# Four attention heads scored from a 32-partition feature tile, and the key and value tiles moved in between the heads

## Chip, cores and metric

One Trainium2 chip, the same program on all 8 of its cores (four cores share one of the two batch elements: each computes its whole attention and keeps a quarter of the output columns). The metric is the device time of one execution on the slowest core, in microseconds (us).

## What is computed

The reference is one layer of three blocks on `x` (2 x 512 x 512). The change lies in the second, a causal self-attention with 16 heads of 32 features; the first (cross-attention over 8192 context rows) and the third (a soft mixture of 8 experts) stand around it.

```python
x = x + xattn(layernorm(x), ctx, ctx, lens, lens, W, b)

def attn(x, W_attn, W_proj):            # x: (B, T=512, 512), 16 heads of 32
    q, k, v = split(x @ W_attn, 3)
    att = einsum('bhqd,bhkd->bhqk', q, k) / sqrt(32)
    att = softmax(where(causal, att, -inf)) * decay_weight_matrix(T)
    y = einsum('bhqk,bhkd->bhqd', att, v)
    return y @ W_proj
x = x + attn(layernorm(x), W_attn, W_proj)
x = x + ffn(x, ...)
```

## The kernel before

Each engine has its program written out by hand, in order, and waits on semaphores. Every float32 product is made of three fp16 products: each operand is split into a high and a low half, and `product` (L1534 to L1538) multiplies high by high, high by low and low by high into one PSUM bank. ScalarE makes the high half (`hi_part` for weights, `qkv_high` out of PSUM), VectorE the low half (`lo_part`, `qkv_low`).

A weight matrix of 512 x 512 is a chunk: SyncE loads it into one of the buffers `raw`, ScalarE and VectorE split it into the two halves `w`. The chunks of this stage are `N_WQ`, `N_WK`, `N_WV` (queries, keys, values), `N_WP` (the projection behind the heads), then `N_EXP`, `N_EXP + 1`, ... (the experts).

The queries and keys are computed turned: feature tile f (128 features = heads 4f to 4f + 3, on partitions) by 512 tokens. A tile is 4 x 3 matmuls of 512 columns, or twice 4 x 3 of 256 columns where the token halves come apart. Value tiles have tokens on partitions. Before: `queries` makes the four query tiles, `keys_values` the four key tiles and value tiles 0 and 1; then the heads begin, with value tiles 2 and 3 behind the scores of heads 0 and 1.

To score a head in one matmul per query tile, the high and low halves of its 32 features are stacked on 128 partitions: `q_stack` holds (high, high, low, low), `k_stack` (high, low, high, low). [...] The heads run in the order 0, 4, 8, 12, 1, ..., which is the order in which the stacks come.

The loop over the heads: per head g TensorE does `score_head(g + 1)` (per query tile the scores and a bf16 matmul that adds the causal mask), `turn_head(g)` (10 transposes of the probabilities) and `head_out(g - 2)` (30 matmuls of 32 columns). VectorE does `head_minimum(g + 1)` (4 row minima from PSUM) and two `head_decay(g)` (L1231); every fourth head it also scales a finished group (`heads_keep`). ScalarE does `head_exponentials(g + 1)` (L722) and `head_high(g)` (L736); GpSimd the low half (L546). `turn_head(g)` waits for the exponentials of g and the decays of g - 1. [...] Behind the heads come `heads_keep(3)`, the transposes of `y` and the projection with `N_WP`.

Of the kernel before, what the change touches and what calls it, by code (L numbers as in the profile page):

```python
# [5 lines left out]
ALU = mybir.AluOpType  # L6
# [75 lines left out]
EXPERT_BUFFERS = [N_EXP % 2, 1 - N_EXP % 2, 2, 3]  # L82
# [21 lines left out]


# [14 lines left out]
def program(nc, x, x_own, ctx_stream, square_stream, first_stream, second_stream, lens, xattn_b, gamma,  # L120
            slot_gamma, slot_embeds, b1, b2, consts, out):
    with ExitStack() as ctx:
# [77 lines left out]
        qk = [[view(A, 4 * w + 2 * i, 2, F16, DC, NQ) for i in range(2)] for w in range(2)]  # L200
# [20 lines left out]
        nat = view(S, 20, 4, F32, QT, 512)  # L221
        snT = [view(S, 24 + 8 * i, 8, F16, DC, M) for i in range(2)]
# [22 lines left out]
        w += [[view(A, 8 + 4 * u + 2 * i, 2, F16, CT, 512) for i in range(2)] for u in range(2)]  # L245

# [67 lines left out]
        q_stacked = [sem(f"q_stacked{j}") for j in range(P // HD)]  # L314
        k_stacked = [sem(f"k_stacked{j}") for j in range(P // HD)]
# [66 lines left out]
        HEADS = [P // HD * c + j for j in range(P // HD) for c in range(DC)]  # L382
        STACKED = 16 * P // HD
        HEAD_PIECES = [slice(0, QT * P), slice(QT * P, NB)]

# [34 lines left out]
        def _(sp):  # L420
# [64 lines left out]
            for n in (N_WK, N_WV, N_WP):  # L485
                load(n)


            for s, (stack, done, parts) in enumerate(((q_stack, q_stacked, (0, 0, 1, 1)),
                                                      (k_stack, k_stacked, (0, 1, 0, 1)))):  # L490
                sp.wait_ge(qkv_lo, QT * (s + 1))
                for j in range(P // HD):
                    for g, part in enumerate(parts):
                        sp.dma_start(stack[HD * g:HD * (g + 1), DC * j:DC * (j + 1), :],  # L494
                                     qk[s][part][HD * j:HD * (j + 1), :, :]).then_inc(done[j], 16)
            load(N_EXP)
            load(N_EXP + 1)
# [61 lines left out]
        def _(act):  # L559
            def hi_part(n):  # L560

                u, before = chunk_buffer(n), chunk_before(n)
                act.wait_ge(raw_loaded[u], 16 * chunk_use(n))
                if before is not None:
# [3 lines left out]
                nc.scalar.activation(flat(w[u][0]), raw[u], ACT.Copy,  # L568
                                     scale=1.0 if n == N_WQ else UP).then_inc(split_hi, 1)
# [120 lines left out]
            turn_hi("sn", 6, snT[0])  # L690

            nc.scalar.activation(table[:, 1:2], exp_up[:, 0:1], ACT.Exp)

            def qkv_high(n, t, dst):
                act.wait_ge(products, products_after(n - 1) + t + 1)
                src = psum[:, 4 + t % 4, :]
# [4 lines left out]
            for s, n in enumerate((N_WQ, N_WK)):  # L701
                for f in range(DC):
                    qkv_high(n, f, qk[s][0][:, f, :])
                if n == N_WQ:
                    hi_part(N_WV)
            hi_part(N_WP)
            for t in range(2):
                qkv_high(N_WV, t, v_nat[0][:, :, t, :])
# [102 lines left out]
            def tokens_high(*tiles):  # L811
                for t in tiles:
                    act.wait_ge(z_rows, t + 1)
                    act.wait_ge(factor_ready, t // 2 + 1)
                    nc.scalar.activation(xn_nat[0][:, t, :], nat[:, t, :], ACT.Copy,
# [105 lines left out]
        def _(dve):  # L921
# [8 lines left out]
            def lo_part(n):  # L930
                u = chunk_buffer(n)
                dve.wait_ge(split_hi, n + 1)
                nc.vector.scalar_tensor_tensor(flat(w[u][1]), raw[u], UP, flat(w[u][0]),  # L933
# [270 lines left out]
            def qkv_low(s, t, dst, hi):  # L1204
                dve.wait_ge(qkv_hi, QT * s + t + 1)
                src = psum[:, 4 + t % 4, :]
                if s == 2:
                    src = src.rearrange("p (h d) -> p h d", h=H)
                nc.vector.scalar_tensor_tensor(dst, src, QKV_SCALE[N_WQ + s], hi, ALU.mult, ALU.subtract).then_inc(qkv_lo, 1)

            for s, n in enumerate((N_WQ, N_WK)):
                for f in range(DC):
                    qkv_low(s, f, *(qk[s][i][:, f, :] for i in (1, 0)))
                if n == N_WQ:
                    lo_part(N_WV)
            lo_part(N_WP)
            for t in range(2):
                qkv_low(2, t, *(v_nat[i][:, :, t, :] for i in (1, 0)))
# [20 lines left out]
            def heads_keep(i):  # L1239
# [4 lines left out]
                    y_nat.rearrange("p q (c j) d -> p q c j d", j=P // HD)[:, :, :, i, :],  # L1244
                    psum[:, 6 + i % 2, :].rearrange("p (q c d) -> p q c d", q=QT, c=KEPT), 1.0 / (UP * PROB_UP),
# [3 lines left out]
            def head_step(g):  # L1249
                u, scores = g % 2, g + 1 < H  # L1250
                if scores:
                    for n in range(len(SCORE_BANKS)):
                        head_minimum(g + 1, n)
                dve.wait_ge(head_turned, g + 1)
                if g >= 2:
                    dve.wait_ge(head_lo, g - 1)
                if g == 0:

                    for j in range(P // HD):
                        dve.wait_ge(q_stacked[j], STACKED)  # L1260
                        dve.wait_ge(k_stacked[j], STACKED)
# [10 lines left out]
            qkv_low(2, 2, *(v_nat[i][:, :, 2, :] for i in (1, 0)))  # L1272
            for g in range(H):
                head_step(g)
                if g == 1:
                    qkv_low(2, 3, *(v_nat[i][:, :, 3, :] for i in (1, 0)))
# [14 lines left out]
            def center(k):  # L1291
# [3 lines left out]
                for t in tiles:  # L1295
                    nc.vector.scalar_tensor_tensor(nat[:, t, :], resid[:, t, :], mean_var[:, t, 0:1], run_sum[:, :],
                                                   ALU.subtract, ALU.mult).then_inc(z_rows, 1)

            def normalise(k):
# [10 lines left out]
                for t in tiles:  # L1310
                    dve.wait_ge(z_rows, t + 1)
                    nc.vector.scalar_tensor_tensor(nat_scaled[:, t, :], nat[:, t, :], factor[:, t:t + 1],
# [25 lines left out]
            def tokens_low(*tiles):  # L1338
                for t in tiles:
                    dve.wait_ge(xn_hi, t + 1)  # L1340
                    nc.vector.scalar_tensor_tensor(xn_nat[1][:, t, :], nat[:, t, :], factor_up[:, t:t + 1],
# [191 lines left out]
        def _(pe):  # L1533
# [160 lines left out]
            def project(n, what, src, t):  # L1694
                pe.wait_ge(split_lo, n + 1)
                wait_turned(what, t)
                u = chunk_buffer(n)
                for c in range(DC):
                    last = product(psum[:, 4 + t % 4, :], [x_[:, c, t * P:(t + 1) * P] for x_ in src],
                                   [x_[:, c, :] for x_ in w[u]], c == 0, c == DC - 1)  # L1700
# [19 lines left out]
            def queries(half, features):  # L1720
                cols = slice(P * half[0], P * (half[-1] + 1))
                u = chunk_buffer(N_WQ)
                wait_turned("hn", half[-1])
                pe.wait_ge(split_lo, N_WQ + 1)
                pe.wait_ge(proj_kept, QT)
                for f in features:
                    for c in range(DC):
                        last = product(psum[:, 4 + f, cols], [x_[:, c, f * P:(f + 1) * P] for x_ in w[u]],
                                       [x_[:, c, cols] for x_ in tT], c == 0, c == DC - 1)
                    if half[-1] == QT - 1:  # L1730
# [366 lines left out]
```

## Time and profile before

| | |
|---|---|
| median of 3 runs | 815.8 us (815.65 to 816.16) |
| the profiled execution | 817.12 us, its span on the slowest core 815.3 us |
| spans of the 8 cores | 811.4 to 815.3 us |
| busy in the span | PE 96%, DVE 74%, ACT 57%, POOL 25% |
| the head stage, from the first score to the transposes of y | 395.73 to 462.57 us |

PE is TensorE's matmul row, PEld its weight loads, DVE VectorE, ACT ScalarE, POOL GpSimd, SP SyncE. Times in rows are microseconds from the span's start. A matmul's own duration holds a pipelined tail (a 512-column one is shown with 0.38 us, while the next starts 0.22 us later), so TensorE's work is read from start to start.

### The profile page before, as it was taken

How to read it: one execution, taken by the hardware profiler on the slowest of the kernel's cores; microseconds unless marked ns; L12 is line 12 of the kernel's file. 1: busy time of each engine (PE TensorE's matmuls, PEld its weight loads, DVE VectorE, ACT ScalarE, POOL GpSimd, SP SyncE). 2: the span in 40 equal slices, each digit the busy share in tenths (PEclk: the TensorE clock that was granted, in tenths of full speed). 3: DMA queues.
4: the chain of work that ended last, by engine and by line, in shares of the span. 5: the costliest groups of instructions: out<-in, count | busy, mean ns of one | idle time of the engine just before them, and what ended most of it. 6: DMA issues, size and time to landing. Idle time of an engine off the chain costs nothing.

```text
span 815.3 us, 13183 instructions; the slowest of 8 cores (811.4 to 815.3 us)
## 1 busy us (share of the span) xinstructions
PE 786.3 (96%) x5498; PEld 507.1 (62%) x5498; DVE 601.4 (74%) x665; ACT 464.0 (57%) x648; POOL 205.3 (25%) x94
## 2 busy tenths in 40 slices
PE   6999999999999999999888899999999999999997
PEld 5544444478444444457466655555688888888885
DVE  5977777788879978676699798988675756574662
ACT  3111111137556887645599634667577876686772
POOL 0000000002999999730077300003310000000000
PEclk9999999999999999999999999999999999999999
DMA  6533333332775222244810000001274467447610
GB/s 180 172 103 104 104 104 103 104 104 62 174 256 162 104 102 96 104 112 128 197 64 2 2 1 1 0 1 53 104 258 147 153 218 243 137 149 248 215 45 14
DMA packets 18060, 94.35 MB, mean 116 GB/s; under 512 B 2384, under 2 KB 2896, under 8 KB 8272
## 3 DMA queue, kind: packets, MB, share of 16 engines
q1 hardware_dynamic: 18000, 93.50, 36.2%
q8 instruction: 44, 0.72, 0.4%
q14 instruction: 16, 0.13, 0.1%
HBM read 89.04 MB, written 0.26 MB: 110 GB/s over the span
## 4 chain that ended last, share of the span: by engine, by line
PE 79%; DVE 7%; ACT 7%; SPq 2%; issue 2%; DMA 1%; DVEq 0%; ACTq 0%
PE psum L1536 25%; PE psum L1538 24%; PE psum L1537 24%; SPq L494 2%; ACT A L722 2%; DVE A L1231 1%; DVE A L1126 1%; PE psum L1561 1%; PE psum L1986 1%; PE psum L1872 1%; PE psum L1784 1%; PE psum L1890 1%; ACT whi L568 1%; ACT S L644 1%; DMA A<-in_x 1%
## 5 line engine op out<-in xcount | busy, mean ns | idle before, releaser
L568 ACT ACTIVATE whi<-raw 128x2048 f16<-128x2048 f32 x52 | 99.2, 1908 | 192.8 <-PE psum L1538 156.0
L1536 PE MATMUL psum<-A,whi 128*128 128x512 f16 (+1 forms) x576 | 204.7, 355 | 2.5 <-DVE wlo L973 0.9
L1538 PE MATMUL psum<-A,wlo 128*128 128x512 f16 (+1 forms) x576 | 204.7, 355 | 0.0
L1537 PE MATMUL psum<-A,whi 128*128 128x512 f16 (+1 forms) x576 | 204.7, 355 | 0.0
L532 POOL TENSOR_TENSOR run_sum<-run_sum,S 128x512 f32<-128x512 f32 x64 | 135.9, 2124 | 205.2 <-DVE A L1082 198.0
L933 DVE SCALAR_TENSOR_TENSOR wlo<-raw,whi 128x2048 f16<-128x2048 f32 x50 | 118.9, 2378 | 55.6 <-ACT whi L568 55.6
L1536 PEld LDWEIGHTS psum<-A,whi 128*128 128x128 f16 x576 | 56.4, 98 | 59.1 <-issue 2.6
L1538 PEld LDWEIGHTS psum<-A,wlo 128*128 128x128 f16 x576 | 56.4, 98 | 54.3
L1537 PEld LDWEIGHTS psum<-A,whi 128*128 128x128 f16 x576 | 56.4, 98 | 53.4
L1536 PE MATMUL psum<-S,whi 128*128 128x256 f16 (+1 forms) x304 | 84.6, 278 | 1.0 <-DVE S L962 1.0
L1537 PE MATMUL psum<-S,whi 128*128 128x256 f16 (+1 forms) x304 | 84.6, 278 | 0.0
L1538 PE MATMUL psum<-S,wlo 128*128 128x256 f16 (+1 forms) x304 | 84.6, 278 | 0.0
L1536 PE MATMUL psum<-S,A 128*128 128x256 f16 (+1 forms) x416 | 83.5, 236 | 1.0 <-POOL A L546 0.9
L1537 PE MATMUL psum<-S,A 128*128 128x256 f16 (+1 forms) x416 | 83.4, 235 | 0.0
L1538 PE MATMUL psum<-S,A 128*128 128x256 f16 (+1 forms) x416 | 83.4, 235 | 0.0
L877 ACT ACTIVATE S<-psum,b_cols 128x256 f32<-128x256 f32 x128 | 52.4, 468 | 30.8 <-PE psum L1538 30.8
L1479 DVE SCALAR_TENSOR_TENSOR S<-S 128x1024 f16<-128x1024 f32 (+1 forms) x33 | 39.3, 1192 | 40.9 <-ACT S L890 36.7
L1009 DVE SCALAR_TENSOR_TENSOR S<-qneg,kmask,psum 128x512 f32<-128x512 f32 x60 | 44.7, 745 | 31.7 <-PE psum L1538 31.7
L1536 PE MATMUL psum<-S 128*128 128x256 f16 (+1 forms) x192 | 59.1, 308 | 1.1 <-DVE S L962 0.5
L1537 PE MATMUL psum<-S 128*128 128x256 f16 (+1 forms) x192 | 59.1, 308 | 0.0
L1538 PE MATMUL psum<-S 128*128 128x256 f16 (+1 forms) x192 | 59.1, 308 | 0.0
L546 POOL TENSOR_TENSOR A<-A 128x1280 f16<-128x1280 f32 x15 | 39.3, 2623 | 58.3 <-ACT A L736 58.3
(208 smaller groups left out, 1411.2 us busy)
## 6 DMA issues: line engine op xcount, KB each, us to landing
raw<-in_ctx_stream SPq DMA_DIRECT2D x31, 1024.0 KB, 6.0
raw<-in_first_stream SPq DMA_DIRECT2D x16, 1024.0 KB, 11.5
A<-in_first_stream SPq DMA_DIRECT2D x16, 1024.0 KB, 15.6
S<-in_second_stream SPq DMA_DIRECT2D x8, 1024.0 KB, 6.5
raw<-in_square_stream SPq DMA_DIRECT2D x5, 1024.0 KB, 6.1
S<-in_slot_embeds SPq DMA_DIRECT2D x4, 1024.0 KB, 9.7
S<-A SPq DMA_DIRECT2D x32, 128.0 KB, 2.4
A<-in_x SPq DMA_DIRECT2D x4, 256.0 KB, 6.2
```

Source lines behind the costliest of these rows:

```text
L494: sp.dma_start(stack[HD * g:HD * (g + 1), DC * j:DC * (j + 1), :], qk[s][part][HD * j:HD * (j + 1), :, :]).then_inc(done[j], 16)
L532: nc.gpsimd.tensor_tensor(run_sum[:, :], run_sum[:, :], S[:, tile, :], ALU.add).then_inc(sum_kept, 1)
L546: nc.gpsimd.tensor_tensor(prob_16[g % 2][1], prob_t[g % 2], prob_16[g % 2][0], ALU.subtract).then_inc(head_lo, 1)
L568: nc.scalar.activation(flat(w[u][0]), raw[u], ACT.Copy, scale=1.0 if n == N_WQ else UP).then_inc(split_hi, 1)
L722: last = nc.scalar.activation(prob[u][:, PROB_AT[q]:PROB_AT[q] + width], psum[:, bank, at:at + width], ACT.Exp, bias=head_min[:, u, c:c + ...
L877: nc.scalar.activation(hid[i % 2][:, k, :], hidden_tile(i, k), ACT.Gelu, bias=b1_cols[:, CT * i + k:CT * i + k + 1], scale=DOWN).then_inc( ...
L933: nc.vector.scalar_tensor_tensor(flat(w[u][1]), raw[u], UP, flat(w[u][0]), ALU.mult, ALU.subtract).then_inc(split_lo, 1)
L1009: nc.vector.scalar_tensor_tensor(S[:, tile, :], qneg[:, :], kmask[:, tile:tile + 1], psum[:, tile % 8, :], ALU.mult, ALU.add).then_inc(sco ...
L1479: nc.vector.scalar_tensor_tensor(hid_16[i % 2][1][:, part, :], hid[i % 2][:, part, :], UP, hid_16[i % 2][0][:, part, :], ALU.mult, ALU.sub ...
L1536: nc.tensor.matmul(out_, lhs[0], rhs[0], start=start, stop=False)
L1537: nc.tensor.matmul(out_, lhs[0], rhs[1], start=False, stop=False)
L1538: return nc.tensor.matmul(out_, lhs[1], rhs[0], start=False, stop=stop)
```

## The change

- The key tile of heads 0 to 3 is made right behind the query tiles' first halves. Key tiles 1 to 3 and the four value tiles are made inside the loop: key tile 1 behind the scores of head 0, values 0 and 1 in step 1, values 2 and 3 in step 2, key tile 2 by halves in steps 3 and 4, key tile 3 in steps 6 and 7 (`QKV`, `QKV_HALVES`). They use PSUM banks 6 and 7, and each waits until the one before it in its bank is split (`bank_free`).
- The heads run in their natural order. Heads 0 to 3 take their scores from the halves of feature tile 0 (`first_feature`): `product` on 32 partitions, three matmuls where the stack took one.
- The halves of feature tiles 1 to 3 are staged in tile S (`other_features`; the keys use the same place as the queries), stored to a tensor in HBM and loaded from there as stacks for heads 4 to 15: 8 stores and 16 loads in place of 32 copies. The first key eviction behind the scores of head 0 waits for the queries' store.
- `N_WV` and `N_WP` are split into places of their own; `N_WP`'s split moves from ahead of the heads to steps 0 and 1. `N_EXP` takes buffer 0, and `N_EXP + 1` is loaded only after the projection, since `N_WP`'s halves lie in its buffer. `z_nat` and the order of `y_nat` follow from these places.

```diff
-EXPERT_BUFFERS = [N_EXP % 2, 1 - N_EXP % 2, 2, 3]
+EXPERT_BUFFERS = [N_WP % 2, 1 - N_WP % 2, 2, 3]
+QKV = [(N_WQ, 0), (N_WK, 0), (N_WQ, 1), (N_WQ, 2), (N_WQ, 3), (N_WK, 1), (N_WV, 0), (N_WV, 1), (N_WV, 2), (N_WV, 3),
+       (N_WK, 2), (N_WK, 3)]
+QKV_BANKS = [4, 0, 5, 6, 7, 6, 7, 6, 7, 6, 7, 7]
...
+        QKV_HALVES = {3: (2, 0), 4: (2, 1), 6: (3, 0), 7: (3, 1)}
+        EARLY = {1: (N_WV, 0), 2: (N_WV, 2)}
+        EVICTED = {0: (N_WK, 1), 1: (N_WV, 1), 2: (N_WV, 3), 4: (N_WK, 2), 7: (N_WK, 3)}
...
+        VALUE_BANKS = [6, 6, 7, 6]
...
+            store(0, 1, DC - 1)
+            stack(0, 1, DC - 1)
+            for f in (1, 2, 3):
+                store(1, f, f)
+                stack(1, f, f)
             load(N_EXP)
+
+            sp.wait_ge(products, products_after(N_WP))
             load(N_EXP + 1)
...
+                if n == N_WK and t == 1:
+
+                    act.wait_ge(stored_rows[0][DC - 1], 32)
...
             head_exponentials(0)
-            qkv_high(N_WV, 2, v_nat[0][:, :, 2, :])
             for g in range(H - 1):
+                if g in EARLY:
+                    qkv_high(*EARLY[g])
+                if g in EVICTED:
+                    qkv_high(*EVICTED[g])
                 head_exponentials(g + 1)
-                if g == 1:
-                    qkv_high(N_WV, 3, v_nat[0][:, :, 3, :])
                 head_high(g)
+                if g == 0:
+                    hi_part(N_WP)
...
-                if g == 0:
-
-                    for j in range(P // HD):
-                        dve.wait_ge(q_stacked[j], STACKED)
-                        dve.wait_ge(k_stacked[j], STACKED)
...
+            wait_turned("hn", 3)
+            pe.wait_ge(split_lo, N_WK + 1)
+            features(N_WK, 0, 0)
+            for n, f in QKV[:5]:
+                features(n, f, 1)
...
+                        if direct:
+
+                            rows = slice(HD * g, HD * (g + 1))
+                            queries = [first_feature[0][rows, i, q * P:(q + 1) * P] for i in range(2)]
+                            keys = [first_feature[1][rows, i, 0:width] for i in range(2)]
+                            product(psum[:, bank, at:at + width], queries, keys, True, False)
+                        else:
+                            nc.tensor.matmul(psum[:, bank, at:at + width], q_stack[:, g, q * P:(q + 1) * P],
+                                             k_stack[:, g, 0:width], start=True, stop=False)
...
             score_head(0)
-            keys_values(1, N_WV, 2)
-
-            pe.wait_ge(qkv_lo, 2 * QT + 2)
+            features(N_WK, 1, 0)
+            features(N_WK, 1, 1)
...
             for g in range(H):
+                if g == 1:
+                    pe.wait_ge(split_lo, N_WV + 1)
+                if g in (1, 2):
+                    token_values(2 * g - 2)
+                    token_values(2 * g - 1)
+                if g in QKV_HALVES:
+                    features(N_WK, *QKV_HALVES[g])
                 if g + 1 < H:
                     score_head(g + 1)
                 turn_head(g)
-                if g == 0:
-                    keys_values(1, N_WV, 3)
```

TensorE where the scores of head 0 are made. In the kernel before, L1769 is a stack's scores, L1771 the causal matmul, and value tile 2 follows:

```order
L1769 MATMUL psum<-S 128x128 [waits q_stacked0,k_stacked0,setup_done,turned_lo]
L1771 MATMUL psum<-causal,ident 128x128
L1769 MATMUL psum<-S 128x384
L1771 MATMUL psum<-causal,ident 128x128
L1769 MATMUL psum<-S 128x256
L1771 MATMUL psum<-causal,ident 128x128
L1769 MATMUL psum<-S 128x512
L1771 MATMUL psum<-causal,ident 128x128
```

The same place in the changed kernel, whose lines have other numbers: L1591 to L1593 are `product`, L1836 is the causal matmul.

```order
L1591 MATMUL psum<-S 128x128 [waits qkv_lo,setup_done,turned_lo]
L1592 MATMUL psum<-S 128x128
L1593 MATMUL psum<-S 128x128
L1836 MATMUL psum<-causal,ident 128x128
L1591 MATMUL psum<-S 128x384
L1592 MATMUL psum<-S 128x384
L1593 MATMUL psum<-S 128x384
L1836 MATMUL psum<-causal,ident 128x128
```

Four matmuls per query tile stand where two did; the three of `product` address a tile of 32 x 128 of the array (32 partitions), the causal one the whole 128 x 128. The wait is on the split of the first key tile, no longer on stacks.

SyncE from the last three square chunks on. Before (L430 is `load`, L494 the stack copies):

```order
L430 DMA raw<-in_square_stream 128x2048 [waits split_lo] x3
L494 DMA S<-A 32x2048 [waits qkv_lo]
L494 DMA S<-A 32x2048 x15
L494 DMA S<-A 32x2048 [waits qkv_lo]
L494 DMA S<-A 32x2048 x15
L430 DMA raw<-in_first_stream 128x2048 [waits split_lo] x2
```

And in the changed kernel (L523 `store`, L533 `stack`):

```order
L458 DMA raw<-in_square_stream 128x2048 [waits split_lo] x3
L523 DMA features_out<-S 128x3x512 [waits qkv_lo]
L523 DMA features_out<-S 128x3x512
L533 DMA S<-features_out 32x12x512 [waits q_stored3]
L533 DMA S<-features_out 32x12x512 x3
L523 DMA features_out<-S 128x512 [waits qkv_lo]
L523 DMA features_out<-S 128x512
L533 DMA S<-features_out 32x4x512 [waits k_stored1]
L533 DMA S<-features_out 32x4x512 x3
```

The last four rows come twice more, for key tiles 2 and 3, ahead of the loads of the first expert chunks.

ScalarE between the exponentials (L777) of heads 0 and 2 in the changed kernel; L760 is `qkv_high`, L791 `head_high`:

```order
L760 ACTIVATE S<-psum 128x512 [waits q_stored3,products]
L777 ACTIVATE A,head_sum<-psum,head_min 128x128 [waits head_reduced]
L777 ACTIVATE A,head_sum<-psum,head_min 128x384
L777 ACTIVATE A,head_sum<-psum,head_min 128x256 [waits head_reduced]
L777 ACTIVATE A,head_sum<-psum,head_min 128x512 [waits head_reduced]
L791 ACTIVATE A<-A 128x1280 [waits head_decayed]
```

The first of these rows is new here: the eviction of key tile 1, with a wait on the queries' store, ahead of the exponentials of head 1.

## Rows read from the trace of the kernel before

**Rows 1.** Stages: stretch, length, busy us (instructions) by engine, clock, DMA share, GB/s.

```profile
395.73:412.21 16.48, 14.20 (x116) 9.54 (x117) 11.76 (x24) 11.04 (x33) 4.00 (x2) 0.90 0.78 216
412.21:426.39 14.18, 12.20 (x199) 9.53 (x196) 13.72 (x28) 13.08 (x37) 10.08 (x5) 1.00 0.01 3
```

**Rows 2.** SyncE's queue in order of time: the stack copies.

```profile
380.92 21.37 SPq L494 DMA_DIRECT2D S<-A  x32
```

**Rows 3.** VectorE: the key weights' low half, and the first decay.

```profile
372.35 2.28 DVE L933 SCALAR_TENSOR_TENSOR wlo<-raw,whi 128x2048 f16<-128x2048 f32 x1
...
404.21 0.69 DVE L1231 TENSOR_TENSOR A<-psum,cst 128x512 f32<-128x512 f32 x1 [2.01 <-DMA S<-A]
```

**Rows 4.** TensorE: the scores of head 0, and the product behind them.

```profile
395.73 0.22 PE L1769 MATMUL psum<-S 128*128 128x128 f16 x1 [0.65 <-DMA S<-A]
395.78 0.22 PE L1771 MATMUL psum<-causal,ident 128*128 128x128 bf16 x1
395.84 0.32 PE L1769 MATMUL psum<-S 128*128 128x384 f16 x1
396.00 0.22 PE L1771 MATMUL psum<-causal,ident 128*128 128x128 bf16 x1
...
396.49 0.38 PE L1536 MATMUL psum<-whi,S 128*128 128x512 f16 x1
```

**Rows 5.** TensorE: head 4's scores begin; later a step's transposes, output, next scores.

```profile
412.21 0.22 PE L1769 MATMUL psum<-S 128*128 128x128 f16 x1
...
417.11 1.26 PE L1784 MATMUL psum<-cst,A 128*128 128x128 f32 x10
...
418.21 0.18 PE L1536 MATMUL psum<-S,A 128*128 128x32 f16 x1
...
418.96 0.22 PE L1769 MATMUL psum<-S 128*128 128x128 f16 x1
```

**Rows 6.** ScalarE: two key tiles; exponentials of heads 4, 5, 8, 12; one `head_high`.

```profile
384.75 0.60 ACT L699 ACTIVATE A<-psum 128x512 f16<-128x512 f32 x1 [1.99 <-PE psum L1538]
387.34 0.60 ACT L699 ACTIVATE A<-psum 128x512 f16<-128x512 f32 x1 [1.99 <-PE psum L1538]
...
414.64 0.35 ACT L722 ACTIVATE A<-psum,head_min 128x128 f32<-128x128 f32 x1
...
416.65 1.28 ACT L736 ACTIVATE A<-A 128x1280 f16<-128x1280 f32 x1
417.81 0.38 ACT L722 ACTIVATE A<-psum,head_min 128x128 f32<-128x128 f32 x1
...
428.41 0.38 ACT L722 ACTIVATE A<-psum,head_min 128x128 f32<-128x128 f32 x1
...
442.41 0.37 ACT L722 ACTIVATE A<-psum,head_min 128x128 f32<-128x128 f32 x1
```

**Rows 7.** TensorE: the second half of query tile 0 begins.

```profile
374.13 0.27 PE L1536 MATMUL psum<-S,whi 128*128 128x256 f16 x1
374.24 0.27 PE L1537 MATMUL psum<-S,whi 128*128 128x256 f16 x1
```

**Rows 8.** TensorE's weight load for a causal matmul of head 4.

```profile
412.22 0.10 PEld L1771 LDWEIGHTS psum<-causal,ident 128*128 128x128 bf16 x1
```

**Rows 9.** Transfers by line: KB each, median us from issue to landing.

```profile
raw<-in_first_stream SPq DMA_DIRECT2D x16, 1024.0 KB, 11.5
S<-A SPq DMA_DIRECT2D x32, 128.0 KB, 2.4
cst<-in_consts SPq DMA_DIRECT2D x1, 320.0 KB, 3.1
out<-S SPq DMA_DIRECT2D x2, 128.0 KB, 2.3
```

**Rows 10.** Chain: the last projection tile; ScalarE: the second expert chunk's split.

```profile
478.59 0.60 DVE S L1181
...
503.80 1.90 ACT L568 ACTIVATE whi<-raw 128x2048 f16<-128x2048 f32 x1
```

More of the change, by code:

```diff
@@ L245, in program, with weights, staged @@
         w += [[view(A, 8 + 4 * u + 2 * i, 2, F16, CT, 512) for i in range(2)] for u in range(2)]
+        value_16 = [view(S, 20 + 2 * i, 2, F16, CT, 512) for i in range(2)]
+        proj_16 = [raw[1].bitcast(F16)[:, i * 2048:(i + 1) * 2048].rearrange("p (a n) -> p a n", a=CT) for i in range(2)]
+        def weights(n):
+            return value_16 if n == N_WV else proj_16 if n == N_WP else w[chunk_buffer(n)]
+        def staged(s, f):
+            return first_feature[s] if f == 0 else other_features[:, f - 1, :, :]
         raw_loaded = [sem(f"raw_loaded{u}") for u in range(WBUFS)]
@@ L484, in _, with store, stack @@
             sp.dma_start(decay_blocks, consts[1][:, C_BLOCKS:C_ALL]).then_inc(blocks_loaded, 16)
[L485 to L491, printed above, removed]
-                for j in range(P // HD):
-                    for g, part in enumerate(parts):
-                        sp.dma_start(stack[HD * g:HD * (g + 1), DC * j:DC * (j + 1), :],
-                                     qk[s][part][HD * j:HD * (j + 1), :, :]).then_inc(done[j], 16)
+            load(N_WK)
+            load(N_WV)
+            load(N_WP)
+            stacks = ((q_stack, (0, 0, 1, 1)), (k_stack, (0, 1, 0, 1)))
+            def store(s, first, last):
+                sp.wait_ge(qkv_lo, QKV_DONE[(N_WQ + s, last)])
+                for i in range(2):
+                    sp.dma_start(features_out[s][i, first:last + 1, :, :].rearrange("f p n -> p f n"),
+                                 other_features[:, first - 1:last, i, :]).then_inc(stored_rows[s][last], 16)
+            def stack(s, first, last):
+                to, parts = stacks[s]
+                heads = slice(P // HD * first, P // HD * (last + 1))
+                sp.wait_ge(stored_rows[s][last], 32)
+                for g, part in enumerate(parts):
+                    rows = features_out[s][part].rearrange("f (j d) n -> (f j) d n", d=HD)
+                    sp.dma_start(to[HD * g:HD * (g + 1), heads, :], rows[heads].rearrange("h d n -> d h n")
+                                 ).then_inc((q_stacked, k_stacked)[s][last], 16)
+            store(0, 1, DC - 1)
[3 more added lines that the diff above has]
+                stack(1, f, f)
             load(N_EXP)
+            sp.wait_ge(products, products_after(N_WP))
             load(N_EXP + 1)
@@ L563, in hi_part @@
                 act.wait_ge(raw_loaded[u], 16 * chunk_use(n))
-                if before is not None:
+                if n == N_WP:
+                    act.wait_ge(split_lo, N_WV + 1)
+                elif n == N_EXP:
+                    act.wait_ge(products, products_after(N_WV))
+                elif before is not None and n != N_WV:
                     act.wait_ge(products, products_after(before))
@@ L1717, in _ @@
             turn("sn", 4)
[L1720 to L1730, printed above, removed]
-                        last.then_inc(products, 1)
@@ L1733, in _, with bank_free, features @@
-            queries(halves[0], range(0, 2))
+            def bank_free(n, t):
+                at = QKV_DONE[(n, t)] - 1
+                earlier = [m for m in range(at) if QKV_BANKS[m] == QKV_BANKS[at]]
+                if earlier:
+                    pe.wait_ge(qkv_lo, earlier[-1] + 1)
+                return QKV_BANKS[at]
+            def features(n, f, h):
+                bank = bank_free(n, f)
+                cols = HALF[h]
+                for c in range(DC):
+                    last = product(psum[:, bank, cols], [x_[:, c, f * P:(f + 1) * P] for x_ in weights(n)],
+                                   [x_[:, c, cols] for x_ in tT], c == 0, c == DC - 1)
+                if h == 1:
+                    last.then_inc(products, 1)
@@ new lines, in token_values @@
+            def token_values(t):
+                bank = bank_free(N_WV, t)
+                for c in range(DC):
+                    last = product(psum[:, bank, :], [x_[:, c, t * P:(t + 1) * P] for x_ in tT],
+                                   [x_[:, c, :] for x_ in weights(N_WV)], c == 0, c == DC - 1)
+                last.then_inc(products, 1)
+            wait_turned("hn", 1)
+            pe.wait_ge(split_lo, N_WQ + 1)
+            pe.wait_ge(proj_kept, QT)
+            features(N_WQ, 0, 0)
```

133 lines of the change are left out of this document (63 added, 70 removed).

## The prediction

> **What bounds the kernel now.** I read the stages first (busy time by engine in stretches), then the timelines of TensorE, VectorE, ScalarE and SyncE around the heads, then the transfers. Two regimes follow each other. From the first scores to head 4's (the first stretch in [rows 1]) TensorE waits for stacks: SyncE spends 21.37 us issuing 32 copies [rows 2]; the scores of head 0 wait 0.65 us for one [rows 4], and the first decay 2.01 us for the last [rows 3], because the probabilities lie where the copies' source lay. Afterwards no transfer is left and VectorE and ScalarE are busy 13.72 and 13.08 us of 14.18 [rows 1]: a loop of exponentials, scores, minima and decays turns once per head. It takes 414.64 to 428.41 us for heads 4 to 7 and 14.00 us for the next four [rows 6], 3.44 to 3.5 us a head. TensorE's work in a head is less, from start to start: scores 395.73 to 396.49, 0.76 us [rows 4]; transposes 1.10 and output 0.75 us [rows 5]; together 2.61. So some 0.83 us a head are free on TensorE once the stacks are there, and the change fills them with products that stood ahead of the heads.
>
> **The change, step by step.**
>
> *The heads start earlier.* A feature or value tile takes 2.59 us of TensorE (two evictions of key tiles lie 387.34 - 384.75 apart [rows 6]), a half tile 1.30 (12 matmuls at 0.11 us [rows 7]). Before, the second halves of the queries begin at 374.13 [rows 7], and the heads' first scores at 395.73. Now the first key tile comes first there and needs the key weights' low half, which ends at 372.35 + 2.28 = 374.63 [rows 3]; with some 0.1 us for the semaphore, 374.75: a wait of 0.6 us. Six half tiles (one key, one key, four query) are 7.8 us, so head 0's scores begin at 382.5, 13.2 us earlier. ScalarE's split of the value weights, now ahead of these evictions, hides under those products.
>
> *What then lies on TensorE up to head 4's scores.* Direct scores: of the 0.76 us the four causal matmuls take 4 x 0.055 = 0.22 and the scores 0.54; three matmuls in place of one give 3 x 0.54 + 0.22 = 1.84 us. No row shows a matmul on 32 partitions; bounds from rows are 0.76 (the three as cheap as one) and 3.46 us (twice as slow per column, as the float32 transposes are, 0.11 us for 128 columns [rows 5]); I take 0.22 us per 512 columns, the rate of every fp16 matmul shown. The sum: four direct scores 7.4, key tile 1 2.6, four value tiles 10.4, three rounds of transposes 3.3, one output 0.75, half of key tile 2 1.3: 25.7 us. The others need less in those steps (ScalarE 2.01 for exponentials, 414.64 to 416.65 [rows 6], and 1.16 for `head_high` a head, 0.6 an eviction), but one wait remains: the output of head 0 needs value tile 3's low half, which stands behind head 3's minima on VectorE and so comes some 0.5 us late. Head 4's scores: 382.5 + 25.7 + 0.5 = 408.7, against 412.21 [rows 5]. The gain there is 3.5 us of the 13.2: the tiles were moved, not removed, and direct scores add 4 x 1.08 = 4.3.
>
> *What heads 4 to 7 give back.* Three half tiles remain. With one of them a step is 2.61 + 1.30 = 3.91 us of TensorE, more than the loop's 3.44. Three such steps and one as before: 3 x 3.91 + 3.44 = 15.2 against 13.77 [rows 6], 1.4 us lost. From head 8 on each engine does what it did. **Sum: 3.5 - 1.4 = 2.1 us gained**, of which I keep 1.9, since the evictions (0.6 us on ScalarE [rows 6]) also lengthen the loop in two of these steps.
>
> *The switches of the array.* Each direct query tile goes from a 32 x 128 tile to 128 x 128 and back: 4 heads x 4 tiles x 2 = 32 switches, all on the stretch where TensorE is the bound, so each counts in full. No row shows one. The nearest below: a change of type between fp16 scores and bf16 causal matmuls costs nothing, 395.73, 395.78, 395.84, 396.00 [rows 4] are spaced by their columns. Above: if TensorE had to empty first, each costs the pipelined tail, 0.22 shown for 128 columns against 0.055 spacing, 0.165 us [rows 4]; and a weight load, now 0.10 us under other work [rows 8], would stand open, 0.27. Over 32: 0 to 5.3 or 8.6 us. I take 0, from the row of the same instructions, and keep the rest as a rival.
>
> *Transfers.* 24 take the place of 32; SyncE's issue (21.37/32 = 0.67 us each) is ahead of need. The queries' store of 2 x 384 KB begins at about 384.2. Between 2.3 us for 128 KB and 11.5 for 1024 KB [rows 9] I take 4. Key tile 1's eviction waits for it on ScalarE, with head 1's exponentials and head 0's `head_high` queued behind; TensorE asks for that tile's low half only with value tile 1 (same bank), at about 392.5, so a store of up to 6.4 us costs nothing, and longer ones their excess. The query stacks and key tile 1's are due at 408.7, 20 us after that. Key tile 2's are tight: split at 415.6, stored at 418.5 (0.6 + 2.3), four loads issued by 421.2 and landed at 423.6 (2.4), or 424.3 at the 3.1 us of a 320 KB load [rows 9]; due at about 424.2. Key tile 3's have 4 us to spare.
>
> *Costed at nothing.* The split of `N_WP` in steps 0 and 1 lies under value tiles (ScalarE 1.9 us [rows 10], VectorE 2.3 [rows 3]); uncovered it would cost 2.3. The output of head 4 now waits for the first `heads_keep`, which is ahead of a decay that the transposes of the same step wait for anyway. `N_EXP + 1` is loaded after the projection's last tile, 478.59, and split at 503.80 [rows 10]; 25 us cover the 11.5 of such a load [rows 9]. The other new places for data move no instruction on these engines.
>
> Against the profiled execution's 817.12 us the sum gives 815.2; the median is 1.3 lower, so 815.8 - 1.9 = **813.9 us**.
>
> **Rivals.** A change under 0.2% (1.6 us) can't be told from none here.
>
> *The array drains at a switch: slower.* For it: mixing tile sizes is new in this kernel, and the tail of 0.165 us exists in every row. Against: the tail overlaps the next matmul everywhere, across types too. At 0.06 us a switch the gain is gone; from (1.9 + 1.6)/32 = 0.11 it is slower by over 0.2%. At the full tail: 815.8 - 1.9 + 5.3 = 819.2; with open weight loads 822.5. The Trainium skill ("TensorEngine Tiling (Array Packing)", Key Properties) says that changing the tiling mode, not just the tile, drains the TensorE; no run so far shows it. By that rule the time would be about 819 us, by the rows on types 813.9.
>
> *Cheap switches, 0.03 to 0.11 us.* The array empties only partly: 815 to 817.4, near no change.
>
> *Stacks late at head 8.* If key tile 2's store and its loads each land 2 us later than taken, head 8's scores wait 4 - 0.6 = 3.4 us and the loop moves as a whole: 815.8 - 1.9 + 3.4 = 817.3; at 1 us each, 815.3. It decides from 0.6 us in all. Against: the queue is empty there, DMA share 0.01 [rows 1].
>
> **How the numbers follow.** Forecast (switches under 0.03 us, 813.2 to 814.8): 0.44, of which 0.35 is faster by over 0.2%. Drain in full, slower by over 0.2%: 0.28. Cheap switches: 0.20, within 0.2%. Late stacks: 0.08, of which 0.05 within 0.2%, 0.02 slower and 0.01 faster. So faster 0.36, same 0.34, slower 0.30. The range: 812.6 below (half tiles fit the free time after all, 3.5 less 0.3) to 819.5 above (the full tail), leaving out the drain with open weight loads.
>
> **What the next profile would show.** Right: head 0's scores at about 382.5, no gap over 0.6 us on TensorE from there to head 4's scores at 408.7, a direct score of 1.84 us, head 8's exponentials at 426.5, and a granted clock of 1.00 (2.4 GHz) over the stretch whose mean is 0.90 now [rows 1]. A drain would show as starts more than 0.055 us after a causal or first 128-column matmul, and a direct score of up to 3.2 us. Late stacks would show as a wait of head 8's scores for a transfer. A store over 6.4 us would show on ScalarE ahead of head 1's exponentials. The forecast is wrong if a switch costs over 0.06 us, or if the loop of heads 4 to 7 loses more than the 1.4 us.

## The result, and the profile after

The changed kernel takes 817.63 us (median of all 12 executions) against 816.25 us of the kernel before in the same rounds: a ratio of 1.0018, 95% interval 1.001 to 1.0025, so 1.5 us slower where 1.9 us faster was forecast. Executions in which one die ran longer at a lower clock are left out of this ratio and of every one below. The profiled execution took 818.15 us, its slowest core (core 6) spans 816.4 us.

Two executions don't start the heads at the same moment, so places are compared from one instruction that both have: VectorE's low half of the key weights, at 372.35 us before [rows 3]. VectorE after, that instruction (start, duration, line, operation):

```profile
371.98 2.28 DVE L991 SCALAR_TENSOR_TENSOR wlo<-raw,whi 128x2048 f16<-128x2048 f32 x1
```

TensorE after: the first key tile's product behind it, the direct scores of head 0 (L1591 to L1593 are the three products of a score, L1836 its causal matmul), the product behind them, the output of head 0, head 4's first scores, and head 8's:

```profile
374.40 0.27 PE L1591 MATMUL psum<-S,whi 128*128 128x256 f16 x1 [0.48 <-DVE wlo L991]
...
382.36 0.23 PE L1591 MATMUL psum<-S 32*128 32x128 f16 x1
382.42 0.21 PE L1592 MATMUL psum<-S 32*128 32x128 f16 x1
382.48 0.21 PE L1593 MATMUL psum<-S 32*128 32x128 f16 x1
382.63 0.23 PE L1836 MATMUL psum<-causal,ident 128*128 128x128 bf16 x1
382.79 0.33 PE L1591 MATMUL psum<-S 32*128 32x384 f16 x1
...
383.12 0.32 PE L1593 MATMUL psum<-S 32*128 32x384 f16 x1
383.38 0.23 PE L1836 MATMUL psum<-causal,ident 128*128 128x128 bf16 x1
...
384.36 0.37 PE L1592 MATMUL psum<-S 32*128 32x512 f16 x1
384.57 0.37 PE L1593 MATMUL psum<-S 32*128 32x512 f16 x1
384.88 0.23 PE L1836 MATMUL psum<-causal,ident 128*128 128x128 bf16 x1
384.95 0.27 PE L1591 MATMUL psum<-S,whi 128*128 128x256 f16 x1
...
409.81 0.18 PE L1591 MATMUL psum<-S,A 128*128 128x32 f16 x1 [0.38 <-DVE S L1271]
...
411.86 0.22 PE L1834 MATMUL psum<-S 128*128 128x128 f16 x1
...
427.31 0.22 PE L1834 MATMUL psum<-S 128*128 128x128 f16 x1
```

Read the starts, not the durations. Inside a group the starts are spaced by the columns, 0.06 us for 128 and 0.21 to 0.22 for 512, as before [rows 4]: a matmul on 32 partitions is neither faster nor slower. At each passage between a 32\*128 and a 128\*128 row the start is late: 382.48 + 0.055 = 382.54, and the causal matmul starts at 382.63; 382.63 + 0.055 = 382.69, and the next score starts at 382.79; 383.12 + 0.16 = 383.28 against 383.38. Each is late by 0.09 to 0.10 us. No wait is named there, and the program has none: it isn't a semaphore that holds the engine. A direct score takes 384.95 - 382.36 = 2.59 us, with 7 of its 8 switches inside: the first stands ahead of its first start.

Busy time by stretch (length; PE, PEld, DVE, ACT, POOL; clock, DMA share, GB/s), from head 0's first scores to head 4's, and the two stretches of [rows 1]:

```profile
382.36:411.86 29.50, 29.12 (x209) 16.39 (x209) 17.52 (x30) 17.07 (x42) 5.91 (x2) 1.00 0.46 107
...
395.73:412.21 16.48, 16.10 (x128) 9.07 (x127) 11.17 (x17) 9.37 (x23) 4.76 (x2) 1.00 0.28 63
412.21:426.39 14.18, 13.57 (x218) 11.96 (x217) 13.27 (x27) 11.92 (x34) 8.93 (x4) 1.00 0.21 59
```

TensorE is shown busy 29.12 of 29.50 us, at a granted clock of 1.00 (2.4 GHz). Before, cores 1, 2 and 7 had 0.90 over the first of the two stretches of [rows 1], core 2 being the slowest, and the other five 1.00. The late starts lie inside the modelled ends of the matmuls before them, so the busy time counts them as work.

ScalarE after: key tile 1's eviction, and the exponentials of heads 4, 8, 9 and 12, with key tile 3's eviction between two of them:

```profile
388.63 0.60 ACT L760 ACTIVATE S<-psum 128x512 f16<-128x512 f32 x1 [1.98 <-DMA features_out<-S]
...
413.19 0.37 ACT L777 ACTIVATE A<-psum,head_min 128x128 f32<-128x128 f32 x1 [0.70 <-DVE head_min L1282]
...
428.34 0.60 ACT L760 ACTIVATE S<-psum 128x512 f16<-128x512 f32 x1
428.81 0.38 ACT L777 ACTIVATE A<-psum,head_min 128x128 f32<-128x128 f32 x1
...
432.86 0.35 ACT L777 ACTIVATE A<-psum,head_min 128x128 f32<-128x128 f32 x1
...
443.43 0.38 ACT L777 ACTIVATE A<-psum,head_min 128x128 f32<-128x128 f32 x1
```

Against [rows 6], and counted from the key weights' low half, head 4's exponentials are 1.1 us earlier (413.19 - 371.98 = 41.21, was 414.64 - 372.35 = 42.29), head 8's 0.8 later (56.83, was 56.06), head 12's 1.4 later (71.45, was 70.06). That last figure is the result. It isn't an effect of the clock: on core 0, which has 1.00 in both profiles, it is 442.33 - 370.87 = 71.46 against 441.48 - 371.51 = 69.97, 1.5 later.

Transfers after, by line (KB each, median us from issue to landing):

```profile
S<-features_out SPq DMA_DIRECT2D x4, 384.0 KB, 6.7
S<-features_out SPq DMA_DIRECT2D x12, 128.0 KB, 2.9
...
features_out<-S SPq DMA_DIRECT2D x2, 384.0 KB, 4.1
features_out<-S SPq DMA_DIRECT2D x6, 128.0 KB, 1.9
```

### The profile page after: what moved, and what is told of

Its sections match the earlier page's. It is cut to its first block, busy times and chain, and to the rows that moved or that the text cites. A ratio compares the mean times of both kernels' runs of the same rounds, so it can differ in the third digit from the quotient of the medians.

```text
span 816.4 us, 13323 instructions; the slowest of 8 cores (813.5 to 816.4 us)
## 1 busy us (share of the span) xinstructions
PE 793.7 (97%) x5578; PEld 514.5 (63%) x5578; DVE 602.0 (74%) x665; ACT 464.7 (57%) x648; POOL 205.8 (25%) x94
## 3 DMA queue, kind: packets, MB, share of 16 engines
HBM read 92.18 MB, written 1.84 MB: 115 GB/s over the span
## 4 chain that ended last, share of the span: by engine, by line
PE 85%; DVE 7%; ACT 6%; issue 2%; DMA 1%; SPq 0%; DVEq 0%; ACTq 0%
PE psum L1591 26%; PE psum L1593 26%; PE psum L1592 26%; PE psum L1849 1%; DVE A L1184 1%; PE psum L1616 1%; ACT A L777 1%; DVE A L1288 1%; PE psum L2058 1%; PE psum L1944 1%; PE psum L1962 1%; ACT whi L621 1%; ACT S L697 1%; ACT A L712 1%; DMA A<-in_x 1%
## 5 line engine op out<-in xcount | busy, mean ns | idle before, releaser
L1591 PE MATMUL psum<-A,whi 128*128 128x512 f16 (+1 forms) x576 | 204.7, 355 | 1.6 <-DVE A L1184 0.8
L1593 PE MATMUL psum<-A,wlo 128*128 128x512 f16 (+1 forms) x576 | 204.7, 355 | 0.0
L621 ACT ACTIVATE whi<-raw 128x2048 f16<-128x2048 f32 x50 | 95.4, 1908 | 187.9 <-PE psum L1593 156.2
L991 DVE SCALAR_TENSOR_TENSOR wlo<-raw,whi 128x2048 f16<-128x2048 f32 x48 | 114.2, 2379 | 48.5 <-ACT whi L621 48.5
L1591 PEld LDWEIGHTS psum<-A,whi 128*128 128x128 f16 x576 | 56.4, 98 | 57.8 <-issue 2.4
L1593 PEld LDWEIGHTS psum<-A,wlo 128*128 128x128 f16 x576 | 56.3, 98 | 54.4
L1591 PE MATMUL psum<-S,whi 128*128 128x256 f16 x320 | 87.2, 273 | 1.4 <-DVE S L1020 1.0
L1593 PE MATMUL psum<-S,wlo 128*128 128x256 f16 x320 | 87.2, 273 | 0.0
L1592 PE MATMUL psum<-S,whi 128*128 128x256 f16 x320 | 87.2, 273 | 0.0
L1591 PE MATMUL psum<-S,A 128*128 128x256 f16 (+1 forms) x416 | 83.5, 236 | 1.4 <-POOL A L593 0.9
L1593 PE MATMUL psum<-S,A 128*128 128x256 f16 (+1 forms) x416 | 83.4, 235 | 0.0
L1591 PE MATMUL psum<-S 128*128 128x256 f16 (+2 forms) x224 | 70.1, 313 | 1.1 <-DVE S L1020 0.6
L1593 PE MATMUL psum<-S 128*128 128x256 f16 (+2 forms) x224 | 69.9, 312 | 0.0
L1592 PE MATMUL psum<-S 128*128 128x256 f16 (+2 forms) x224 | 69.9, 312 | 0.0
```

Of the source, the lines that this page charges most:

```text
L621: nc.scalar.activation(flat(weights(n)[0]), raw[u], ACT.Copy, scale=1.0 if n == N_WQ else UP).then_inc(split_hi, 1)
L991: nc.vector.scalar_tensor_tensor(flat(weights(n)[1]), raw[u], UP, flat(weights(n)[0]), ALU.mult, ALU.subtract).then_inc(split_lo, 1)
L1591: nc.tensor.matmul(out_, lhs[0], rhs[0], start=start, stop=False)
L1592: nc.tensor.matmul(out_, lhs[0], rhs[1], start=False, stop=False)
L1593: return nc.tensor.matmul(out_, lhs[1], rhs[0], start=False, stop=stop)
```

## Experiments

**Theory S**: each passage between tiles costs some 0.10 us of TensorE, 32 of them 3.2 us, and the rest goes as forecast. **Theory L**: the passages are nothing, and the loop or the transfers give the gain back. The gaps in the rows above speak for S, but a gap in a trace isn't yet a cause of the end.

**No switches (e1_full_array).** The queries of heads 0 to 3 are also written into copies of 128 partitions that are zero outside the head's own 32 rows, so the direct scores run on the whole array with the same columns. Query tile 0 is split in four pieces for it, and GpSimd zeroes the copies.

```diff
-                            rows = slice(HD * g, HD * (g + 1))
-                            queries = [first_feature[0][rows, i, q * P:(q + 1) * P] for i in range(2)]
-                            keys = [first_feature[1][rows, i, 0:width] for i in range(2)]
+                            queries = [padded[:, g, i, q * P:(q + 1) * P] for i in range(2)]
+                            keys = [first_feature[1][:, i, 0:width] for i in range(2)]
```

> Heads 0 to 3 with the same three matmuls per query tile and the same columns, but on all 128 partitions: the queries of each head lie in a copy whose other 96 partitions are zero. No change of the array's tile is left (0 for 32). Theory S (each of the 32 switches cost 0.10 us on TensorE, and nothing else in the changed kernel went against the forecast): head 0's scores take 1.84 us from start to start of what follows for 2.58, the transposes of y begin 3.2 us earlier against the second query halves, the ratio to the kernel before falls from 1.0018 to about 0.998. Theory L (the loss lies in the loop, in key tile 1's eviction behind the store and in the half tiles of steps 3 to 7, not in the array): the ratio stays at 1.002, or rises a little, since ScalarE and VectorE split query tile 0 in four pieces each.

Measured: 0.9978 (0.9967 to 0.9988) against the kernel before, 1.8 us faster. From 1.0018 to 0.9978 are 0.0040, 3.3 us of 816. TensorE, head 0's direct score (L1614 to L1616 and L1858) and head 4's first score:

```profile
381.89 0.22 PE L1614 MATMUL psum<-S 128*128 128x128 f16 x1
381.94 0.22 PE L1615 MATMUL psum<-S 128*128 128x128 f16 x1
382.00 0.22 PE L1616 MATMUL psum<-S 128*128 128x128 f16 x1
382.05 0.22 PE L1858 MATMUL psum<-causal,ident 128*128 128x128 bf16 x1
382.11 0.33 PE L1614 MATMUL psum<-S 128*128 128x384 f16 x1
...
383.74 0.27 PE L1614 MATMUL psum<-S,whi 128*128 128x256 f16 x1
...
408.17 0.22 PE L1856 MATMUL psum<-S 128*128 128x128 f16 x1
```

The gaps are gone, and a direct score takes 383.74 - 381.89 = 1.85 us. Head 0's to head 4's scores take 408.17 - 381.89 = 26.28 us against 29.50 with the switches: 3.22 us, 0.10 for each of the 31 switches that lie between. Theory S holds, theory L falls.

The weight loads of the first causal matmul, in the changed kernel and then in e1:

```profile
382.62 0.10 PEld L1836 LDWEIGHTS psum<-causal,ident 128*128 128x128 bf16 x1
```

```profile
382.00 0.10 PEld L1858 LDWEIGHTS psum<-causal,ident 128*128 128x128 bf16 x1
```

In e1 it starts with the matmul before, 0.05 us ahead of its own. At the switch it starts 0.01 us ahead of its own, so the load is held back too. How much of the 0.10 us is the emptying of the array, and how much the load that no longer lies under a matmul, isn't told apart.

**Half the switches (e2_grouped).** The causal matmuls of a direct head stand together behind its scores, apart from tile 0's, whose PSUM bank holds a second tile: 16 switches in place of 32.

```diff
...
+                        for q, at in tiles:
+                            direct_scores(q, bank, at)
+                            if q == 0:
+                                mask(q, bank, at)
+                    for n, (bank, tiles) in enumerate(SCORE_BANKS):
+                        mask(tiles[-1][0], bank, tiles[-1][1]).then_inc(head_scores, 1)
```

> The changed kernel with the causal matmuls of a direct head behind all its scores, but for query tile 0, whose bank is shared: 4 switches of the array's tile per direct head for 8, 16 in all for 32; the same matmuls otherwise. Theory S: 1.6 us less, ratio about 1.000. Theory L: 1.002, or more, since the first minima of a head can only begin when the last scores are made.

Measured: 1.0003 (0.9993 to 1.0013), between the two kernels above, as theory S has it. TensorE's score of head 0, and later the output of head 0:

```profile
382.38 0.22 PE L1591 MATMUL psum<-S 32*128 32x128 f16 x1
...
384.06 0.37 PE L1593 MATMUL psum<-S 32*128 32x512 f16 x1
384.37 0.34 PE L1829 MATMUL psum<-causal,ident 128*128 128x128 bf16 x3
384.55 0.27 PE L1591 MATMUL psum<-S,whi 128*128 128x256 f16 x1
...
409.05 0.18 PE L1591 MATMUL psum<-S,A 128*128 128x32 f16 x1 [1.26 <-DVE S L1271]
```

It takes 2.17 us, with 3 switches inside it in place of 7: (2.17 - 1.85)/3 = 0.11 us each, as (2.59 - 1.85)/7 = 0.11 in the changed kernel. The gap into the group is 384.37 - 384.06 - 0.216 = 0.09. Head 0's to head 4's scores, though, take 411.11 - 382.38 = 28.73 us, only 0.77 less than with all switches: the wait for value tile 3's low half is 1.26 us where the changed kernel has 0.38, so 0.88 of the 1.6 us are given back there.

**Twice the switches (e3_double).** Each causal matmul is cut into two halves of 64 columns, one behind the first score product and one behind the last: 64 switches.

```diff
-                            product(psum[:, bank, at:at + width], queries, keys, True, False)
...
+                            to = psum[:, bank, at:at + width]
+                            nc.tensor.matmul(to, queries[0], keys[0], start=True, stop=False)
+                            nc.tensor.matmul(psum[:, bank, at + q * P:at + q * P + P // 2], ident16[:, :],
+                                             causal16[:, 0:P // 2], start=False, stop=False)
...
```

> The changed kernel with the causal matmul of each direct query tile cut in two of 64 columns, one behind the first and one behind the third score matmul: the same columns, 64 switches for 32. Theory S: 3.2 us more, ratio about 1.0057, and four gaps of 0.10 us in each query tile. Theory L: 1.002 as the changed kernel.

Measured: 1.0127 (1.0111 to 1.0143). The order is right, but theory S missed the size by 0.0070, 5.7 us. The first direct score still follows it: 381.61 to 385.04 are 3.43 us, 1.58 more than 1.85, 0.105 for each of the 15 switches inside it. What came on top goes with TensorE's granted clock. The slowest core by stretches of 2 us, PE alone (length, busy, clock, DMA share, GB/s), from its first direct score:

```profile
382.00:384.00 2.00, 2.00 (x13) 1.00 0.01 4
384.00:386.00 2.00, 2.00 (x11) 0.77 1.04 304
386.00:388.00 2.00, 2.00 (x12) 0.50 0.46 86
388.00:390.00 2.00, 2.00 (x16) 0.88 0.26 71
```

It falls to 0.50 (1.2 GHz) behind the first direct score, while PE is shown busy in every microsecond, and again behind later ones: on this core the mean over 382 to 410 us is 0.76, on the other seven 0.82 to 0.94, where the changed kernel has 1.00. Head 0's to head 4's scores take 421.03 - 381.61 = 39.42 us on this core and 416.12 - 381.58 = 34.54 on core 6, whose mean is 0.94; the two end 4.8 us apart (spans of 823.8 and 819.0 us). By the switches alone it would be some 29.50 + 32 x 0.10 = 32.7 us, an estimate. So this run says nothing against 0.10 us a switch, and shows a second price that the expectation lacked.

**Which work binds without switches (e6_high_only).** As e1, with only the product of the high halves in the direct scores; the two products with a low half are left out.

```diff
-                            product(psum[:, bank, at:at + width], queries, keys, True, False)
+                            nc.tensor.matmul(psum[:, bank, at:at + width], queries[0], keys[0], start=True, stop=False)
```

> e1_full_array with only the first of the three score matmuls in heads 0 to 3 (high by high; the two products with a low half are left out): 1.08 us less of TensorE a head, 4.3 in all. If TensorE bounds the stretch up to head 4 as the forecast has it, 2.6 us of them come out (in heads 0 and 1 the chain of minima and exponentials takes over as the bound): ratio 0.9978 - 0.0032 = about 0.9946. Rival: ScalarE and VectorE bound that stretch already: no change, 0.998.

Measured: 0.995 (0.9926 to 0.9974), 0.0028 or 2.3 us below e1, with an interval of about 2 us to each side. Of TensorE's work 4 x 2 x 0.54 = 4.3 us are removed, and the trace shows why not all of it came back. TensorE's waits from head 0's scores to head 4's:

```profile
382.47 0.28 PE L1614 MATMUL psum<-S,whi 128*128 128x256 f16 x1 [0.18 <-DVE S L1294]
395.40 0.39 PE L1614 MATMUL psum<-S 128*128 128x512 f16 x1 [0.91 <-DVE S L1294]
404.13 0.18 PE L1614 MATMUL psum<-S,A 128*128 128x32 f16 x1 [1.51 <-DVE S L1294]
```

2.6 us of waits for VectorE's low halves stand where e1 has 0.38, so 2.2 of the 4.3 us became waits. Head 0's to head 4's scores take 406.19 - 381.36 = 24.83 us, 1.45 less than in e1; for the remaining 0.65 no row names a wait. TensorE binds the stretch in e1, but VectorE is close behind.

**No switches, the key tile in quarters (e4_full_array_spread, e9_spread_again).** e1, with the second half of query tile 0 ahead of the first key tile, and key tile 3 in quarters over heads 5 to 8 instead of halves.

```diff
-        QKV_HALVES = {3: (2, 0), 4: (2, 1), 6: (3, 0), 7: (3, 1)}
+        QKV_PARTS = {3: (2, 0, 2), 4: (2, 1, 2), 5: (3, 0, 4), 6: (3, 1, 4), 7: (3, 2, 4), 8: (3, 3, 4)}
```

> e1_full_array with two moves: the second half of query tile 0 ahead of the first half of the key tile (it needs no key weights), and key tile 3 in quarters in steps 5 to 8. Theory S: the wait of 0.5 us at the key weights goes (0.3 us), and the four quarters fit the free time of TensorE in a step (0.7 us): 1.0 us below e1_full_array, ratio about 0.9965. Rival: key tile 3's stacks, now split one step later, come too late for head 12, and nothing is gained over e1_full_array.

> The same kernel without the idle matmuls, beside the one above on the same chip: 0.9966 as before by both theories, within its interval of 0.9954 to 0.9978.

Measured: 0.9966 (0.9954 to 0.9978), and on another chip 0.9972 (0.9958 to 0.9986). It beats both kernels: some 2.5 us below the one before. Whether it beats e1 these intervals don't settle, but the profiles show nothing of the 1.0 us that theory S expected. Counted from the key weights' low half, head 12's exponentials come at 439.76 - 371.57 = 68.19 us in e1, 438.88 - 370.77 = 68.11 in e4 and 440.10 - 371.87 = 68.23 in e9. The wait for the key weights went, but 0.51 us for a low half stands ahead of head 0's scores in its place:

```profile
381.09 0.22 PE L1614 MATMUL psum<-S 128*128 128x128 f16 x1 [0.51 <-DVE S L1294]
```

And the rival of that expectation is borne out in part: key tile 3's stacks come later, and in e9's profile head 12's first score waits for them, as on four cores in e4's (0.51 to 1.11 us). In e1 no core waits for a stack from 410 to 446 us.

```profile
438.27 0.23 PE L1857 MATMUL psum<-S 128*128 128x128 f16 x1 [0.44 <-DMA S<-features_out]
```

**The clock behind the heads (e5_warm, e7_before_warm, e8_spread_warm).** In the profiles of both kernels some cores, not the same ones, fall to 1.2 GHz while the last outputs are turned for the projection, between 450 and 480 us; after, core 6 does and core 0 doesn't. Core 6 and then core 0, the turn of the outputs:

```profile
463.58 2.82 PE L1616 MATMUL psum<-cst,S 128*128 128x128 f32 x12 [0.85 <-DVE S L1300]
470.48 1.04 PE L1616 MATMUL psum<-cst,S 128*128 128x128 f32 x8
```

```profile
462.49 1.53 PE L1616 MATMUL psum<-cst,S 128*128 128x128 f32 x12 [0.85 <-DVE S L1300]
467.34 1.04 PE L1616 MATMUL psum<-cst,S 128*128 128x128 f32 x8
```

From the one row to the next are 6.90 us on core 6 and 4.85 on core 0: 2 us. The trial fills TensorE's waits there with 26 idle matmuls of 256 columns, in e4's kernel (e5, and again as e8) and in the one before (e7). One of the four places:

```diff
             turn("sn", 8)
+            keep_warm(6)
             head_out(H - 2)
```

> e4_full_array_spread with 26 matmuls of 256 columns that nobody reads, put into TensorE's waits behind the heads (ahead of the last transposes, the last outputs, the transposes of y and the projection). Theory W (the granted clock falls to 1.2 GHz there on some of the cores, and the slowest core is one of them, 2 us late): 1.00 on all cores from 450 to 480 us, ratio from 0.9966 to about 0.995. Rival: the fall does not hang on these waits, or the added matmuls (0.109 us each, 2.8 in all) delay what they stand ahead of: 0.9966 or more.

> The kernel before with the same 26 idle matmuls behind the heads. Theory W: the clock stays at 1.00 on all cores from 450 to 480 us, and the slowest core gains up to 2 us where it was one of those that fell (3 of 8 in the profile): ratio 0.998 to 0.9995. Rival: no change or slower by what the added matmuls take, 1.000 to 1.002.

> Heads 0 to 3 on the full array, key tile 3 in quarters, and 26 idle 256-column matmuls in the waits behind the heads (the kernel of the warm run again, for its time). If the falls of the clock behind the heads set the end of the slowest core, granted clock 1.00 on all cores from 450 to 480 us and a ratio below that of the same kernel without the idle matmuls by up to 2 us of 816, 0.0025, since a core whose clock fell there ended about 2 us later. If another core or stage sets the end instead, the same ratio within 0.001.

Measured: e5 has two times, 813.48 and 813.0 us, and no ratio; e7 0.9991 (0.9974 to 1.0009); e8 0.9968 (0.9952 to 0.9983), beside 0.9972 for the same kernel without them on the same chip. The clock did what was meant, 1.00 on all eight cores from 450 to 480 us in each of the three profiles, and the time didn't move by what can be told. In e8's profile the slowest core (core 2, 812.2 us; the others 809.7 to 810.6) fell ahead of that place instead. Its two stretches, and head 12's first score:

```profile
410.00:450.00 40.00, 35.26 (x557) 29.66 (x554) 35.47 (x70) 34.77 (x96) 26.64 (x11) 0.96 0.24 68
450.00:480.00 30.00, 27.91 (x278) 18.76 (x277) 26.32 (x47) 15.52 (x27) 5.65 (x3) 1.00 0.10 36
```

```profile
438.21 0.23 PE L1857 MATMUL psum<-S 128*128 128x128 f16 x1 [1.63 <-DMA S<-features_out]
```

The whole fall lies right behind this wait for key tile 3's stacks: TensorE is busy 0.58 of the 2.00 us from 436 to 438, and its clock is 0.69 from 438 to 440 us and 0.50 from 440 to 442.

The falls behind the heads aren't the cause of the 1.5 us: these are there at head 12's exponentials, ahead of the falls. No gain from filling the waits is shown, and the changed kernel itself wasn't run with them filled. Whether falls at other places took this one's part in the timed executions too is open: e8's profile shows one, and e7's shows one on its slowest core (core 2, 813.6 us, 0.97 over 382 to 410 us).

## Why the prediction was wrong

**The step that failed** is the price of the switches: "Over 32: 0 to 5.3 or 8.6 us. I take 0, from the row of the same instructions". A switch costs 0.10 us: 3.22 us for the 31 between head 0's and head 4's first scores, some 3.3 for all 32, and -1.9 + 3.3 = +1.4 against +1.5 measured. The row it leaned on shows matmuls that change their type and stay on 128\*128, so it was the wrong nearest row; the tail of 0.165 us was the nearer. The bounds held it. Of the rivals it was the one of the draining array by its sign, a late start at every switch; the runs don't tell emptying from an open weight load, which that rival priced apart. The size, 0.10 us, is inside what the prediction called cheap switches, and near the 0.11 from which it would be slower by 0.2%. The Trainium skill ("TensorEngine Tiling (Array Packing)", Key Properties) says that changing the tiling mode drains the TensorE. The traces fit that: starts are 0.09 to 0.10 us late at the changes and none is late in e1, where the mode stays.

The other steps, against the rows after:

- *The heads start at 382.5.* 382.36, or 10.38 us behind the start of the key weights' low half where 10.15 was forecast, with a wait for it of 0.48 us (0.6 forecast); 0.1 of the 0.2 us is the first switch. The product starts 374.40 - 374.26 = 0.14 us behind that low half's end, where 0.1 was taken for the semaphore.
- *25.7 + 0.5 us to head 4's scores.* 26.28 us in e1, against 26.2: with the switches away the sum holds to 0.1 us, the direct score to 0.01 (1.85, forecast 1.84), and the one wait for a low half is 0.38 (0.5). Head 4's scores stand at 411.86 in place of 408.7, late by the switches.
- *The lost time of heads 4 to 7.* From head 4's to head 8's exponentials it is 428.81 - 413.19 = 15.62 us against 13.77, so 1.85 were lost where 1.4 was costed, and 0.2 allowed for the evictions.
- *From head 8 on each engine does what it did.* Missed: head 8's step takes 432.86 - 428.81 = 4.05 us against 431.84 - 428.41 = 3.43 before. Key tile 3's eviction stands on VectorE ahead of head 7's decays, 429.44 to 430.04, and ScalarE's `head_high` waits for them (the row below). Heads 8 to 11 take 14.62 us, were 14.00.
- *What paid for these two.* Head 4's exponentials follow its first scores by 413.19 - 411.86 = 1.33 us, before by 2.43 (414.64 - 412.21 [rows 5, 6]), 1.1 us that no step had; why wasn't tested. The two misses, 1.85 - 1.6 + 0.62 = 0.9 us, and this gain nearly cancel, which is why e1's 1.8 us faster is the forecast of 1.9 without the switches. The sum was right there partly by luck.
- *The queries' store.* 4.1 us for 384 KB (4 taken). ScalarE waits 1.98 us for it ahead of key tile 1's eviction, and TensorE shows no gap for it: hidden, as said.
- *Stacks late at head 8.* Fell: on the slowest core its scores at 427.31 wait for no transfer (on core 5 for 0.29 us, on the others for none, and it was to decide from 0.6); key tile 2's stores land in 1.9 us and the loads in 2.9.
- *Costed at nothing.* Held, as far as the rows show: TensorE's only named wait from head 0's to head 4's scores is the 0.38 us above, so `N_WP`'s split is covered, and from head 12's exponentials to the end core 0 takes 813.5 - 442.33 = 371.2 us, before 812.9 - 441.48 = 371.4, so the later load of `N_EXP + 1` costs nothing there.
- *The clock.* 1.00 over the stretch, as said; but five of the eight cores had 1.00 there before, so it shows little. The faster clock isn't a gain by itself, since before TensorE was waiting there.

ScalarE's `head_high` in head 8's step:

```profile
431.68 1.27 ACT L791 ACTIVATE A<-A 128x1280 f16<-128x1280 f32 x1 [0.71 <-DVE A L1288]
```

## What to carry to other kernels

Price a change of TensorE's tile shape between consecutive matmuls like an instruction of its own: 0.10 us here, as much as 240 columns at 2.4 GHz, and find it in the starts of the rows, since neither the busy share nor the list of waits shows it. Where the array is the bound and whole-array matmuls stand between the small ones, as here, zero rows that fill the operand to 128 partitions are cheaper than a smaller tile: the columns cost the same and the switches go. Take the nearest row for an unseen cost by what the operation does to the engine, not by which instructions stand in it.

## What the runs showed of the hardware

- A switch between 32\*128 and 128\*128 costs TensorE 0.09 to 0.11 us in both directions (three kernels); the change between fp16 and bf16 plays no part, since they follow each other without a gap in e1.
- With twice the switches the granted clock fell to 1.2 GHz, though TensorE is shown busy without a pause. Of a direct score's 3.43 us there 1.85 are matmuls spaced by their columns and 1.58 are gaps; in the changed kernel 0.74 of 2.59 are, and the clock stayed. Whether it was the gaps or something else in that kernel wasn't told apart.
- On one core a fall of the clock behind the heads makes a stretch 2 us longer, and yet idle matmuls that prevent it show no gain in the time of the kernel (0.9968 with and 0.9972 without, each known to about 0.0015).
- On one core the clock fell to 1.2 GHz right behind a wait of 1.63 us for stacks (e8's profile).
